# A graph layer on one core: the finish's first pair moved into the drain of the edge loop, and VectorE alone weighing the last step

### What is the reference?

```python
xn = _layernorm(x, ln1_g, ln1_b)
q, k, v = (xn @ Wq + bq), (xn @ Wk + bk), (xn @ Wv + bv)      # each reshaped to (n, 8, 32)
ep = ef @ We + be
scores = einsum('ehd,ehd->eh', q[dst], k[src] + ep[:, None, :]) * scale * ew[:, None]
ex = exp(scores - segment_max(scores, dst)[dst])
s = segment_sum(ex, dst)
att = segment_sum((ex / s[dst])[:, :, None] * v[src], dst).reshape(n, D)
x1 = x + alpha * (att @ Wo + bo)
xn2 = _layernorm(x1, ln2_g, ln2_b)
y = x1 + beta * (gelu(xn2 @ W1 + b1) @ W2 + b2)
out = (lambda t: (t - mean(t)) / sqrt(var(t) + 1e-5))(x + y)
```

### What was edited?

Three things are changed. First, the second gate is gone. The weights and the buffers that pair 0 needs (`att` to `xn2T`, the bias rows, `x_in`) now fill the first four ring slots, their loads are issued together once those slots are free, and what still waits for the whole ring is GpSimd's first residual sum and ScalarE's first gelu, each by a semaphore; the gelu table is loaded in the drain. Second, the first pair's steps ahead of its hidden layer, and the attention of pair 1, run at the end of the drain's groups (`open_finish`). Third, in the last step (four groups) VectorE weighs all four slots and ScalarE none.

```diff
+EARLY = 4
...
-        assert at <= 4 * GROUP * KV * 4
-        att, at = carve(r_ring, 4 * GROUP * KV * 4, (2, D), fp32)
+        att, at = carve(r_ring, at, (2, D), fp32)
         attT, at = carve(r_ring, at, (DC, 2 * P), fp32)
         x_in, at = carve(r_ring, at, (2, D), fp32)
         x1, at = carve(r_ring, at, (2, D), fp32)
         xn2, at = carve(r_ring, at, (2, D), fp32)
         xn2T, at = carve(r_ring, at, (DC, 2 * P), fp32)
-        both_a, at = carve(r_ring, at, (2, D), fp32)
+        bo_row, at = carve(r_ring, at, (D,), fp32)
+        b2_row, at = carve(r_ring, at, (D,), fp32)
+        assert at <= EARLY * GROUP * KV * 4
+        both_a, at = carve(r_ring, EARLY * GROUP * KV * 4, (2, D), fp32)
...
+        EARLY_ITEMS = (NG // RING * RING - RING + EARLY) * GROUP_ITEMS
+        def in_last_step(it, c):
+            return number(it, c) >= NG - GROUPS
...
@@ SyncE
-            sp.wait_ge(s_y, (NG - 6) * GROUP_ITEMS)
+            sp.wait_ge(s_y, EARLY_ITEMS)
             (Wo)
+            (bo, b2, x of pair 0)
             (W1, W2)
-            gate(sp, 1)
-            (bo, b2, x of pair 0)
...
@@ GpSimd
-            gate(pool, 1)
...
                 root1(p)
+                if p == 0:
+                    pool.wait_ge(s_y, NG * GROUP_ITEMS)
                 residuals(p, p)
...
@@ ScalarE
-                if not live(it, c):
+                if not live(it, c) or in_last_step(it, c):
                     return
...
+                if number(it, c) == NG + 2:
+                    nc.scalar.activation(warm[:, :], ones[:, 0:1], ACT.Gelu)
             walk(act, group)
-            gate(act, 1)
+            act.wait_ge(s_y, NG * GROUP_ITEMS)
...
@@ TensorE
-                need(pe, s_wa, (number(it, c) + 1) * WEIGHED_BY_SCALAR)
+                need(pe, s_wa, min(number(it, c) + 1, NG - GROUPS) * WEIGHED_BY_SCALAR)
...
+            def open_finish(k):
+                if k == 1:
+                    pe.wait_ge(s_prod, NG)
+                    transpose_att(0)
+                if k == 2:
+                    pe.wait_ge(s_wo, 16)
+                    project_att(0)
+                if k == 3:
+                    transpose_att(1)
+                if k == 5:
+                    transpose_xn2(0)
...
             walk(pe, group)
-            gate(pe, 1)
-            pe.wait_ge(s_w, 48)
-            transpose_att(0)
-            project_att(0)
-            transpose_xn2(0)
-            transpose_att(1)
+            pe.wait_ge(s_w, 32)
+            pe.wait_ge(s_added, NG)
+            pe.wait_ge(s_hot32, NG)
+            pe.wait_ge(s_acc, ITEMS)
...
@@ VectorE
-                v.tensor_tensor(values(c, 1, 2), values(c, 1, 2),
-                                terms(c)[:, 1::2, :].unsqueeze(3).to_broadcast([P, GROUP // 2, H, DH + 1]),
-                                ALU.mult).then_inc(s_wv, 1)
+                first, apart = (0, 1) if in_last_step(it, c) else (1, 2)
+                v.tensor_tensor(values(c, first, apart), values(c, first, apart),
+                                terms(c)[:, first::apart, :].unsqueeze(3)
+                                .to_broadcast([P, GROUP // apart, H, DH + 1]), ALU.mult).then_inc(s_wv, 1)
...
+            def open_finish(k):
+                if k == 0:
+                    dve.wait_ge(s_acc, ITEMS - GROUP_ITEMS * ADD_LAG + GROUP_ITEMS)
+                    attention(0)
+                if k == 1:
+                    place_att(0)
+                if k == 2:
+                    attention(1)
+                    dve.wait_ge(f_bias, 32)
+                    v.tensor_scalar(bo_row, bo_row, alpha, None, ALU.mult).then_inc(f_rows, 1)
+                    v.tensor_scalar(b2_row, b2_row, beta, None, ALU.mult).then_inc(f_rows, 1)
+                if k == 3:
+                    dve.wait_ge(f_rows, 2)
+                    residual(0)
+                if k == 4:
+                    normalise_x1(0)
+                    place_att(1)
+                if k == 6:
+                    place_xn2(0)
...
             walk(dve, group)
-            gate(dve, 1)
-            (scale bo and b2; attention(0), place_att(0), residual(0), normalise_x1(0),
-             attention(1), place_xn2(0), place_att(1))
             pair(0, 0, first=True)
```

More of the change, by code:

```diff
@@ L167, in graph_layer @@
         y_out, at = carve(r_ring, at, (2, D), fp32)
[L168 to L171, removed]
         assert at <= RING * GROUP * KV * 4
@@ L234, in graph_layer @@
         s_x = [sem(f"x_loaded{i}") for i in range(5)]
+        s_wo = sem("projection_weights_loaded")
         s_w = sem("finish_weights_loaded")
-        gates = [sem(f"gate{i}") for i in range(2)]
+        s_gate = sem("prepared")
         s_step = sem("vector_step")
@@ L360, in hold, with gate @@
             eng.sem_inc(s_held, 1)
-        def gate(eng, i):
-            eng.drain().then_inc(gates[i], 1)
-            eng.wait_ge(gates[i], 5)
+        def gate(eng):
+            eng.drain().then_inc(s_gate, 1)
+            eng.wait_ge(s_gate, 5)
+        EARLY_ITEMS = (NG // RING * RING - RING + EARLY) * GROUP_ITEMS
+        assert NG % RING == 0 and ITEMS - 2 * GROUP_ITEMS * ADD_LAG >= ceil_div(n_edges, HALVES * P) + GROUP
+        def in_last_step(it, c):
+            return number(it, c) >= NG - GROUPS
         def load_items(engine, row, first, n, top):
@@ L547, in _ @@
             sp.wait_ge(s_tables_out, 16 * (CCH + 2))
-            gate(sp, 0)
+            gate(sp)
             load_flags(0, 0)
             walk(sp, group, 2)
-            sp.wait_ge(s_y, (NG - 6) * GROUP_ITEMS)
-            sp.dma_start(w_o[:, :, :], A["Wo"].rearrange("(c p) n -> p c n", p=P)).then_inc(s_w, 16)
+            xt = A["x"].rearrange("(t p) d -> p t d", p=P)
+            ot = A["out"].rearrange("(t p) d -> p t d", p=P)
+            sp.wait_ge(s_y, EARLY_ITEMS)
+            sp.dma_start(w_o[:, :, :], A["Wo"].rearrange("(c p) n -> p c n", p=P)).then_inc(s_wo, 16)
+            sp.dma_start(bo_row[:, :], A["bo"].partition_broadcast(P)).then_inc(f_bias, 16)
+            sp.dma_start(b2_row[:, :], A["b2"].partition_broadcast(P)).then_inc(f_bias, 16)
+            sp.dma_start(x_in[:, :, :], xt[:, 0:2, :]).then_inc(f_x, 16)
             sp.dma_start(w_1[:, :, :], A["W1"].rearrange("(c p) n -> p c n", p=P)).then_inc(s_w, 16)
             sp.dma_start(w_2[:, :, :], A["W2"].rearrange("(c p) n -> p c n", p=P)).then_inc(s_w, 16)
-            gate(sp, 1)
[L557 to L561, removed]
             sp.wait_ge(f_both, 1)
@@ L644, in _ @@
             remainder2(NTILES - 1, 1)
-            gate(pool, 0)
+            gate(pool)
             def group(it, c):
@@ L675, in residuals @@
                 pool.tensor_tensor(both[odd][:, :, :], both[odd][:, :, :],
-                                   b2_b.unsqueeze(1).to_broadcast([P, 2, D]), ALU.add).then_inc(f_both, 1)
+                                   b2_row.unsqueeze(1).to_broadcast([P, 2, D]), ALU.add).then_inc(f_both, 1)
             def root2(p):
@@ L769, in _ @@
             part2(NTILES - 1, 1)
-            gate(act, 0)
+            gate(act)
             def weigh_slot(it, c, a):
-                if not live(it, c):
+                if not live(it, c) or in_last_step(it, c):
                     return
@@ L946, in _ @@
             project(NTILES - 1, 1)
-            gate(pe, 0)
+            gate(pe)
             blocks = {}
@@ L1064, in group @@
                 sum_item(it, c - SUM_LAG, 1)
[L1066 to L1072, removed]
-            gate(pe, 1)
+                open_finish(number(it, c) - NG)
             def transpose_att(p):
@@ L1128, in pair @@
                 mlp(p)
-            pe.wait_ge(s_w, 48)
-            transpose_att(0)
-            project_att(0)
-            transpose_xn2(0)
-            transpose_att(1)
+            def open_finish(k):
[9 more added lines that the diff above has]
+                    transpose_xn2(0)
+            for i, name in enumerate(load_items(ENG.PE, block_row, 0, GROUP_ITEMS, BLOCKS - 1)):
+                blocks[i] = name
+            gather_queries(0, 0)
+            pe.wait_ge(s_we, 32)
+            project_edges(0, 0)
+            project_edges(0, 1)
+            walk(pe, group)
+            pe.wait_ge(s_w, 32)
+            pe.wait_ge(s_added, NG)
+            pe.wait_ge(s_hot32, NG)
+            pe.wait_ge(s_acc, ITEMS)
             for p in range(0, PAIRS - 2):
@@ L1552, in residual @@
                     need(dve, f_x1a, 2 * p + u + 1)
-                    v.tensor_tensor(x1[:, u, :], x1[:, u, :], bo_a, ALU.add).then_inc(f_x1, 1)
+                    v.tensor_tensor(x1[:, u, :], x1[:, u, :], bo_row, ALU.add).then_inc(f_x1, 1)
                 need(dve, f_x1, 2 * p + 2)
@@ L1596, in pair @@
                 sum_y(p, odd)
[L1598 to L1604, removed]
+            def open_finish(k):
[17 more added lines that the diff above has]
+                    place_xn2(0)
+            dve.wait_ge(s_tables_out, 16 * (CCH + 2))
+            v.memset(link[0:1, 0], -BIG)
```

(12 more changed lines are left out.)

### Where does the old version spend its time?

The page is one execution under the profiler, slowest core; times in us unless marked ns, Lnnn a source line. Parts: engine busy times, 40 slices in busy tenths (PEclk is TensorE's granted clock), DMA queues, the critical chain, the costliest instruction groups (busy, mean ns, idle before and its releaser), DMA issues. The chain is left out here.

```text
span 1980.4 us, 38735 instructions
## 1 busy us (share of the span) xinstructions
PE 1693.2 (85%) x9470; PEld 1262.4 (64%) x9470; DVE 1694.7 (86%) x3224; ACT 1192.1 (60%) x4658; POOL 1061.7 (54%) x1137
## 2 busy tenths in 40 slices
PE   6996888888888888888888888888886899999998
PEld 4553566666565666656566565555664688888886
DVE  6794999999999999999999999999995566666664
ACT  4662577777777777777777777777776122222222
POOL 4765766666666666666666666666650222222121
PEclk9997799999999999999999999999997899999999
DMA  6325887788887777887877788877871011001110
GB/s 206 111 95 191 243 237 226 230 227 230 231 233 225 224 229 225 235 233 227 240 225 231 226 233 229 228 223 222 229 218 59 22 33 33 29 25 33 33 33 27
DMA packets 208827, 341.16 MB, mean 172 GB/s; under 512 B 31239, under 2 KB 145173, under 8 KB 208613
## 3 DMA queue, kind: packets, MB, share of 16 engines
q0 software_dynamic: 70960, 235.73, 40.6%
q1 hardware_dynamic: 136117, 101.76, 17.7%
q10 hardware_dynamic: 1536, 1.21, 0.2%
HBM read 317.56 MB, written 21.02 MB: 171 GB/s over the span
## 5 line engine op out<-in xcount | busy, mean ns | idle before, releaser
L657 POOL DMA_INDIRECT sb_r_ring<-kv_table,sb_index x880 | 857.6, 975 | 447.0 <-issue 419.4
L703 ACT ACTIVATE sb_r_ring<-sb_r_ring,sb_r_tmp 128x33 f32<-128x33 f32 x3520 | 782.7, 310 | 5.9
L996 PE MATMUL ps<-sb_r_ring,sb_r_tmp 128*128 128x264 f32 x1760 | 512.3, 416 | 6.9 <-DVE sb_r_q L1436 3.1
L960 PE MATMUL ps<-sb_r_q,sb_r_tmp 128*128 x2640 | 356.4, 286 | 47.9 <-DVE sb_r_tmp L1331 24.3
L960 PEld LDWEIGHTS ps<-sb_r_q,sb_r_tmp 128*128 128x128 bf16 x2640 | 254.0, 102 | 153.5 <-issue 108.9
L996 PEld LDWEIGHTS ps<-sb_r_ring,sb_r_tmp 128*128 128x128 f32 x1760 | 313.1, 198 | 47.0 <-issue 13.7
L703 ACT ACTIVATE sb_r_tmp<-ps 1x256 f32<-1x256 f32 (+1 forms) x385 | 174.3, 453 | 267.0 <-PE ps L1004 121.2
L873 ACT ACTIVATE sb_r_ring<-ps,sb_cols 128x256 f32<-128x256 f32 x200 | 94.8, 474 | 344.0 <-PE ps L1106 344.0
L1339 DVE TENSOR_TENSOR sb_r_ring<-sb_r_ring,ps 128x1024 f32<-128x1024 f32 x220 | 267.7, 1217 | 15.9 <-DMA sb_r_ring<-kv_table,sb_index 15.8
L1349 DVE TENSOR_TENSOR sb_r_ring<-sb_r_ring,ps 128x1024 f32<-128x1024 f32 x220 | 267.2, 1214 | 0.0
L1357 DVE TENSOR_REDUCE sb_r_tmp<-sb_r_ring 128x32 f32<-128x1024 f32 x220 | 266.9, 1213 | 0.0
(11 more groups left out here) (144 smaller groups left out, 1791.4 us busy)
## 6 DMA issues: line engine op xcount, KB each, us to landing
sb_r_tmp<-rel_table SPq DMA_DIRECT2D x220, 128.0 KB
sb_r_tmp<-in_ef SPq DMA_DIRECT2D x440, 64.0 KB
sb_r_ring<-kv_table,sb_index POOLq DMA_INDIRECT x880
kv_table<-sb_r_ring SPq DMA_DIRECT2D x50, 260.0 KB, 2.1
sb_r_tmp<-flag_table SPq DMA_DIRECT2D x55, 128.0 KB, 5.1
sb_r_ring<-in_x SPq DMA_DIRECT2D x5, 1280.0 KB, 10.0
sb_r_ring<-in_x SPq DMA_DIRECT2D x25, 256.0 KB, 2.9
out<-sb_r_ring SPq DMA_DIRECT2D x25, 256.0 KB, 2.2
```

The source lines that it names most:

```text
L657: pool.indirect_dma_start(out=ring[:, c % RING, a, :], out_offset=None, in_=kv_table, in_offset=bass.IndirectOffsetOnAxis(ap=index[:, c // ...
L703: return nc.scalar.activation(out, in_, ACT.Copy, **kw)
L960: last = mm(queries_ps(c)[:, a, :], hotT[:, c % RING, a, :], part_of(blocks[c % 2 * GROUP_ITEMS + a // HALVES], part), start=(part == 0), ...
L996: last = mm(bank(6 + i, ROW), hot32[:, c % 2, a, :], ring[:, c % RING, a, D:KV], start=(half == 0), stop=(half == HALVES - 1))
```

### What were the times without the change?

| what | value |
|---|---|
| median of 3 executions | 1984.23 us (1983.28 to 1984.66) |
| the profiled execution | 1982.23 us, span 1980.4 us |
| TensorE busy (matmul) | 1693.2 us (85%) |
| VectorE busy | 1694.7 us (86%) |
| ScalarE busy | 1192.1 us (60%) |
| GpSimd busy | 1061.7 us (54%) |
| mean granted TensorE clock | 0.961 |
| last addition of the edge loop starts | 1525.25 us |
| hidden layer of pair 0 starts (L1106) | 1550.95 us |

### Did it help?

Change in run time: -0.8%.

The changed kernel takes 1968.14 us (1967.63 to 1969.37, 4 runs) against 1984.45 us (4 runs) of the kernel before: ratio 0.992, 95% interval 0.9902 to 0.9937, 16.3 us less, which is under 1% of the time and clear of the noise. The forecast was 1965 us, within 1959 to 1971. Measured again side by side on another occasion, it was 1968.83 against 1982.71 us, ratio 0.9926 (0.9913 to 0.994), 13.9 us less. The profiled execution of the changed kernel took 1969.37 us, with a span of 1967.6 us.

What follows compares the result with a forecast made beforehand. The prediction took the finish to be bound by how early TensorE starts, set by 22 us of VectorE work from 1505.9 us on. Starting near 1528 against 1547.20 us gave 1984.2 - 19 = 1965 us, range 1959 to 1971.

Steps and rivals of the forecast that it cites:

- VectorE's work in its program order: Drain from 1505.9 us: VectorE's work sets the start of pair 1's projection, near 1528 against 1547.20 us.
- 22 us of VectorE work: Drain from 1505.9 us: four weighings (5.6), eight additions (3.9), small items (about 1.7) and moved work (10.8 us).
- 1 or 2 us of waits: Drain with interleaved steps: waits between the steps may add 1 or 2 us.
- the moved work of 10.8 us: First pair's steps moved into the drain: claimed to cost VectorE 10.8 us there.
- TensorE's share: Drain with moved steps: TensorE's work, about 14 us, claimed to fit beside VectorE's 22 us.
- ScalarE paced the drain: Drain before the change, from about 1505.9 us: ScalarE's scalings of two slots set the pace, 3.50 us a group.
- ScalarE leaving the path: Drain after the change: VectorE weighs a whole group in about 1.4 us, so ScalarE no longer sets the pace.
- GpSimd's residual sum and the load of x for pair 1: Start of the finish: both start at the last item's sum and should just hide under the first hidden layer.
- The full clock for the projection: Projection of pair 1, 3.75 us before: a full clock may give back as much as waits add, 1 or 2 us.
- The far rival of the prediction: Finish: TensorE stays at 1.2 GHz through its first 45 us of work, making 2010 us; slower had chance 0.02.
- The forecast of 19 us less: Whole kernel: pair 1's projection starts near 1528 against 1547.20 us, taken as 19 us off the time.

### Why was the prediction right, and where it was not?

The main cause of the gain: the finish's first large work on TensorE that cannot be moved, the projection of pair 1, starts 18.5 us earlier (1528.74 against 1547.20 us), because the serial steps of the first pair now run in idle time of the drain, and the gate with its 3.4 us load of the bias no longer stands behind the edge loop. The shares are read at the start of pair 0's second layer, counted from the last exponentials of the edge loop, from one profile of each kernel. With only the gate gone and the loads early it came at 47.96 instead of 54.05 us, 6.1 us earlier, and with the steps in the drain as well at 35.14 us, another 12.8 us. VectorE alone weighing the last step brought nothing on top of that (35.1 to 37.0 us in three profiles). In the profiles of the kernel before and the changed one, 16.2 us of the 18.5 reach the last normalisation and 12.8 us the end of the span; the medians differ by 16.3 us on one occasion and by 13.9 us on another.

- The prediction had VectorE's work in its program order set the new start, near 1528 us; the projection started at 1528.74 us. That the number came out is in good part luck. The sum had 22 us of VectorE work from 1505.9 us on, with 1 or 2 us of waits. The trace has 15.84 us of work in the 22.10 us up to 1528.0 us, and 6.3 us of waits: 1.9 us for TensorE's first transposition, 3.0 us for the last sum, the rest in short gaps. The mis-sized term is the moved work of 10.8 us, which came to about 6.8 us (a sum of rows): its stretch before held work that did not move into this one, and instructions that GpSimd held up. In between, VectorE was nearly full (3.60 of 4 us from 1520 to 1524 us). TensorE's share was 17.65 us and not about 14, at a mean clock of 0.81; its last sum alone lost 1.8 us at 0.50.
- That ScalarE paced the drain was right for the kernel before and told little of the changed one: the prediction had the early start rest on ScalarE leaving the path, and it came as early with ScalarE weighing. With VectorE alone weighing in the kernel before, the last sum came 6.2 us earlier. With ScalarE given its slots back in the changed kernel, the second layer of pair 0 started 35.1 us after the last exponentials, against 35.1 to 37.0 us in three profiles with VectorE weighing. Weighing by VectorE alone and hiding the first pair in the drain overlap in what they bring: once the gate is gone the first alone brings 7.7 us at the second layer and the second alone 12.8 us, but both together bring only 11.0 to 12.9 us.
- That GpSimd's residual sum and the load of x for pair 1 should just hide under the first hidden layer is the step that failed on the path. They start at the last sum's end (1527.8 us), end at 1533.4 us, and the norm behind them comes after the hidden layer: TensorE idles 1.4 and 1.6 us ahead of two transposes, and of 20.2 us gained at the hidden layer 17.7 us are left. The load is not the whole of it: two items of VectorE's work there, the norm's scaling and the first step of the next attention, took 1.60 and 1.24 us beside GpSimd's next two additions, where they take 0.73 and 0.17 us with GpSimd idle. No run separates the two shares. Letting the residual sum start early removed the wait for x and gained nothing in the time (1969.25 us): the last sum then came 1.6 to 2.5 us later through collisions of GpSimd and VectorE, and ran at the lower clock (3.69 us).
- The full clock for the projection gave 1.8 us, as was allowed for; but in the profile the last sum of the drain ran at the low clock (3.86 against 2.02 us) and so did a part of the second layer (8.57 against 6.96 us), and these took 1.8 and 1.6 us. The far rival of the prediction, TensorE at 1.2 GHz through 45 us of the finish, did not come: the granted clock was at 1.00 again from 1548 us on.
- A term was missing from the sum altogether: the gate's drain of GpSimd. It took 10.58 us where GpSimd was idle; without it the closing drain takes 7.33 instead of 0.79 us and the end comes 3.4 us later. With one such instruction put back behind GpSimd's last gather, and nothing else, the closing wait was 0.2 us again, the tail 3.30 us, and the kernel took 1965.38 us, 18.0 us less than the kernel before beside it. The forecast of 19 us less was missed by 2.7 us on one occasion and by 5.1 us on the other; of the terms that the runs priced, these 3.4 us are the largest. That the forecast time was met within its range does not show that the sum was complete: it left this term out.

What stays open: why the load of x took 4.40 us with the steps behind the drain and 2.74 us in the changed kernel, and what in a kernel decides whether the clock falls ahead of the second layer; the kernel with ScalarE weighing had nearly the same pauses (1.3 and 1.6 us), as had the one with the drain put back (1.1 and 1.6 us), and their second layers ran at full clock (7.07 us). What set the pace of the changed drain from step to step is not separated either: with ScalarE weighing, VectorE had 2 us less to do and the last sum came no earlier.

### What carries over to other kernels?

Before removing a barrier, list what it does besides waiting: a drain that hides in an engine's idle time comes due somewhere else, here behind the last store. Two changes that fill the same idle time do not add up; run each alone and both together before keeping both. And a first step moved forward needs every input moved with it, down to the small sum and the load that the next pair waits for.

### What did the runs show of the hardware?

GpSimd's drain after its 880 indirect DMAs took 10.58, 10.21 and 10.59 us right behind them, in three kernels that have one there, and 7.33 us at the end of the program, some 480 us later, when their data had long been used; in the kernels with the early drain the closing one took 0.79 us. So at the end of the program the cost was not that of waiting for data, and it fell once, on the first drain behind the DMAs. The runs don't show what the drain works off.

In these rows VectorE and GpSimd took turns rather than sharing. With the residual sum early, the weighing issued at 1522.48 us ended at 1524.44 us, which is the end of GpSimd's first addition (1523.32 us) plus its own 1.25 us, give or take 0.15 us; the second addition, issued at 1523.50 us, ended 1.12 us after that. The Trainium skill's page "SBUF — State Buffer", section "Who interferes with whom", says that a VectorE instruction with two inputs in SBUF contends with a GpSimd instruction that reads SBUF, and that the later one is blocked until the earlier one ends. By that rule, the trace agrees: 1.96 against 1.25 us for the weighing, 2.06 against 1.27 us for the addition.
